# Relative-position logits: four heads interleaved, two heads a product, both query tiles in the second feed-forward job; queries and keys projected once and spread by 0/1 products

## The chip, the cores and the metric

One Trainium2 chip, eight cores, no communication between them. Each core runs the same program on its own tokens: batch element b and half of its 512 positions, 256 own query positions with a halo of 100 key positions beside them. The metric is device time in microseconds of the slowest of the eight cores, as a median over runs of the whole program. Profiles show one execution, on its slowest core.

## The reference

A macaron block on x of shape (4, 512, 128) in float32: half a mixture-of-experts feed-forward, attention with learned relative positions, half a feed-forward again, each behind a layer norm.

```python
x = x + 0.5 * ffn(layernorm(x))        # 8 experts, top 2, SwiGLU 128->352->128, and a shared expert 128->192->128
x = x + attn(layernorm(x))             # 16 heads of 8
x = x + 0.5 * ffn(layernorm(x))
# in attn:
logits = einsum('bhqd,bhkd->bhqk', q, k) / sqrt(8)
pos    = relative logits: q (unscaled) times rel_emb[h, 199 distances], added at distances within 99, -1e8 beyond
probs  = softmax(logits + pos); out = probs @ v, projected
```

By the reshape in the reference, the query rows that enter the relative logits are those of other tokens than the rows they are added to. The kernel calls them "afar": 256 more token rows for each core, which go through the first feed-forward and the norm as well.

## The kernel before, in words

The feed-forward is done in three jobs, each over 24 units of up to 128 hidden columns (`UNITS`, NU = 24). Job 0 has the afar tokens and the halo (356 columns), job 1 the own tokens (256 columns, first feed-forward), job 2 the own tokens again after attention. A unit costs TensorE six products on split operands (`up`, lines 950, 951, 954: high times high, low times high, high times low, for both w1 and w3), ScalarE a Silu (`hidden`, line 805), VectorE a product (line 687), GpSimd the weighting by the gate (`weigh`, line 540), and TensorE the float32 `down` product (line 987) five rounds later. `ffn_rounds` writes this as rounds, one unit a round; `all_steps` puts the other work of jobs 0 and 1 into chosen rounds by hand (`put`, `spread_out`). Every engine takes its own steps in the order of the one list `STEPS`, so a step that waits holds back all later steps of its engine. Products in banks 5 to 7 of PSUM share a ring of three (`free_bank`).

The relative logits go through memory. For each of two tiles of 128 queries (`qt`) and each pair of heads, `piece` (line 1029) multiplies the afar queries by the 199 distance embeddings on TensorE; ScalarE copies the 2 x 199 results into `rl` between paddings of -1e8 (line 870); SP writes `rl` to a scratch tensor `rel_rows` in device memory, row pitch `ROW + 1` (line 490), and reads it back with pitch `ROW` (line 500), sixteen query rows a transfer, into `band`, so that each row comes back shifted by one place against the one before: that turns distances into key positions. `rl` holds one tile at a time, so the second tile's copies wait for the first tile's writes to land. Tile 0's pieces lie in the late rounds of job 1, tile 1's (`late`) behind job 1, among the steps of the norm.

Queries and keys are held four times in a partition group of 32 (four heads of 8 rows, four copies: high and low parts against high and low parts), so that one product of 32 rows gives a split-precision logit. `proj` makes them in four products of 256 columns per kind (`wq`, `wk` come with the copies in them), ScalarE evicts each twice (`hi` and `lo`, lines 859 and 861) and VectorE joins the two (`combine`, line 702). Afar queries and halo keys are projected in job 1, own queries and keys (`q`, `k`, eight products) behind it.

Then `head_steps`: for each group of four heads `dot` (line 1050), `score` on VectorE (logits from PSUM plus `skew`, the view of `band` of this head, with the running maximum, line 723), `low` (subtract the maximum, line 731 on VectorE for even heads, line 561 on GpSimd for odd), `turn` (transposes, line 1063), `exp` (ScalarE, line 877), `pv` (line 1085), then the output projection and the norm of job 2. `score` of a tile's first head waits for all eight reads of that tile (`s_sk[qt]`). `warm` steps (line 915) are transposes with no use of their result.

## Time and profile before

| what | value |
|---|---|
| median of 3 runs | 199.38 us (199.36 to 200.68) |
| the profiled execution: its time, and the span of its slowest core | 199.16 us, 197.3 us (core 3) |
| spans of the eight cores | 193.6 to 197.3 us |
| busy: PE, DVE, ACT, POOL | 84%, 44%, 49%, 44% of the span |
| chain that ended last | PE 61%, DMA 17%, DVE 6%, ACT 5%, issue of transfers 5% |

The time lies 1.86 us above the span of the profiled execution, and the median 0.22 us above that execution. A time of instruction is given from the start of the span of core 3. A busy PE is not a PE at its peak: the records of matmuls overlap, and what one costs in a row of others is the distance between starts.

### The profile page before, as it was taken

The page shows a single profiled execution, that of the slowest core. Times are in us where ns is not written, and L with a number is a line of the kernel's source. Part 1 is how long each engine was busy: PE and PEld are TensorE (multiplying, and loading weights), DVE is VectorE, ACT ScalarE, POOL GpSimd, SP SyncE. Part 2 cuts the span into 40 slices and gives each one's busy share as a digit, 9 for nine tenths or more (in the row PEclk, how much of TensorE's full clock was granted, in tenths as well). Part 3 has the DMA queues.
Part 4 walks back from the last instruction along what each step waited for, and adds up shares of the span by engine and source line. Part 5 has one row for each costly group of instructions (what it writes and reads, how often), then busy time and mean ns, then how long its engine had stood idle before and what let it go on. Part 6 is the DMA issues. An engine that isn't in the chain of part 4 may idle for free.

```text
span 197.3 us, 3317 instructions; the slowest of 8 cores (193.6 to 197.3 us)
## 1 busy us (share of the span) xinstructions
PE 166.7 (84%) x1070; PEld 135.7 (69%) x1070; DVE 87.6 (44%) x285; ACT 96.5 (49%) x240; POOL 86.7 (44%) x117
## 2 busy tenths in 40 slices
PE   0396999999999999999899699019996789999993
PEld 0295988788887988879485455016765469899981
DVE  1428546648623554343324773036551037433330
ACT  3256457556453366778658455003352614554440
POOL 3283587584899284254220152015331010666560
PEclk9999699999999999999958979755596999999999
DMA  4999800000000000027399669930000000000000
GB/s 99 245 322 316 287 8 0 3 0 0 5 0 0 0 3 0 0 119 266 53 147 213 254 85 118 122 36 0 3 0 2 5 0 0 3 0 0 0 3 28
DMA packets 9361, 13.55 MB, mean 69 GB/s; under 512 B 1152, under 2 KB 7808, under 8 KB 9344
## 3 DMA queue, kind: packets, MB, share of 16 engines
q1 hardware_dynamic: 9056, 13.23, 29.3%
q8 instruction: 9, 0.15, 0.3%
q10 hardware_dynamic: 288, 0.11, 0.2%
q14 instruction: 8, 0.07, 0.1%
HBM read 9.44 MB, written 3.90 MB: 68 GB/s over the span
## 4 chain that ended last, share of the span: by engine, by line
PE 61%; DMA 17%; DVE 6%; ACT 5%; SPq 5%; issue 4%; POOL 1%; DVEq 0%; ACTq 0%; POOLq 0%
PE bank L987 16%; PE bank L950 10%; PE bank L951 9%; PE bank L954 9%; DMA band<-rel_rows 6%; DMA rel_rows<-rl 6%; DMA band<-w_in 4%; PE bank L1063 4%; PE bank L969 3%; PE bank L1085 2%; SPq L500 2%; PE bank L1029 2%; PE bank L1011 1%; PE bank L915 1%; SPq L477 1%
## 5 line engine op out<-in xcount | busy, mean ns | idle before, releaser
L540 POOL TENSOR_TENSOR g<-g,weight 128x256 f32<-128x256 f32 (+1 forms) x66 | 52.2, 812 | 44.2 <-DVE g L687 20.1
L950 PE MATMUL bank<-xhi,w_hi 128*128 128x256 f32 (+1 forms) x144 | 57.3, 398 | 3.0 <-DVE g L687 2.0
L687 DVE TENSOR_TENSOR g<-th,bank 128x256 f32<-128x256 f32 (+1 forms) x66 | 29.6, 453 | 46.3 <-ACT th L805 41.5
L805 ACT ACTIVATE th<-bank 128x256 f32<-128x256 f32 (+1 forms) x72 | 29.6, 411 | 40.4 <-PE bank L954 36.9
L987 PE MATMUL bank<-g,w 128*128 128x256 f32 (+1 forms) x144 | 46.8, 412 | 0.5 <-POOL g L540 0.4
L951 PE MATMUL bank<-xhi,w_lo 128*128 128x256 f32 (+1 forms) x144 | 44.1, 307 | 0.0
L954 PE MATMUL bank<-xlo,w_hi 128*128 128x256 f32 (+1 forms) x144 | 44.0, 306 | 0.0
L950 PEld LDWEIGHTS bank<-xhi,w_hi 128*128 128x128 f32 x144 | 28.1, 195 | 8.0 <-DVE g L687 2.5
L951 PEld LDWEIGHTS bank<-xhi,w_lo 128*128 128x128 f32 x144 | 28.2, 196 | 3.4 <-issue 0.2
L954 PEld LDWEIGHTS bank<-xlo,w_hi 128*128 128x128 f32 x144 | 28.1, 195 | 0.1
L877 ACT ACTIVATE g<-bank 128x256 f32<-128x256 f32 (+1 forms) x32 | 12.9, 436 | 25.5 <-PE bank L1063 24.9
L987 PEld LDWEIGHTS bank<-g,w 128*128 128x128 f32 x144 | 22.5, 189 | 2.4 <-POOL g L540 1.4
L561 POOL TENSOR_TENSOR weight<-weight,smax 128x328 f32<-128x328 f32 x8 | 6.5, 813 | 20.0 <-DVE smax L723 20.0
L1050 PE MATMUL bank<-k,q 32*128 32x228 f32 (+1 forms) x32 | 6.1, 466 | 10.3 <-DVE smax L723 10.3
L723 DVE CUSTOM_DVE_ANT_0 weight<-bank,band 128x328 f32<-128x328 f32 x16 | 7.4, 494 | 16.4 <-DMA band<-rel_rows 10.4
L527 POOL TENSOR_TENSOR rstd<-ve,mhalf 128x3 f32<-128x3 f32 (+2 forms) x6 | 4.2, 706 | 20.2 <-DVE ve L604 20.2
L1050 PEld LDWEIGHTS bank<-k,q 32*128 32x128 f32 x32 | 3.2, 219 | 13.1 <-issue 10.3
L561 POOL TENSOR_TENSOR sc<-sc,smax 128x228 f32<-128x228 f32 x8 | 4.8, 595 | 16.9 <-DVE smax L723 16.9
L969 PE MATMUL bank<-ident,spread 128*128 128x128 f32 x56 | 10.5, 283 | 0.0
L927 PE MATMUL bank<-ident,xn 128*128 128x128 f32 x7 | 2.0, 362 | 10.1 <-DVE xn L613 10.0
L1085 PE MATMUL bank<-g,v 128*32 128x128 f32 (+1 forms) x160 | 10.3, 331 | 0.2 <-ACT g L877 0.2
L779 ACT CAST w_hi<-band 128x384 fp32r<-128x384 f32 (+3 forms) x16 | 7.7, 505 | 4.9 <-DMA band<-w_in 4.9
(99 smaller groups left out, 232.2 us busy)
## 6 DMA issues: line engine op xcount, KB each, us to landing
rel_rows<-rl SPq DMA_DIRECT2D x4, 920.0 KB, 7.9
band<-rel_rows SPq DMA_DIRECT2D x9, 215.0 KB, 9.4
band<-w_in SPq DMA_DIRECT2D x10, 192.0 KB, 6.5
w<-w_in SPq DMA_DIRECT2D x2, 384.0 KB, 7.6
wide<-wide_in SPq DMA_DIRECT2D x1, 768.0 KB, 10.8
band<-w_in SPq DMA_DIRECT2D x2, 256.0 KB, 7.7
w<-w_in SPq DMA_DIRECT2D x1, 512.0 KB, 8.8
band<-w_in SPq DMA_DIRECT2D x2, 224.0 KB, 8.1
```

Source lines behind the costliest of these rows:

```text
L540: nc.gpsimd.tensor_tensor(gc[0:m, at, 0:w], g[0:m, n % G_RING, 0:w], weight[0:m, UNITS[u][0][0], 0:w], ALU.mult).then_inc(s_gc, 1)
L561: nc.gpsimd.tensor_tensor(at, at, smax[:, n % SMAX_RING:n % SMAX_RING + 1].broadcast_to(at.shape), ALU.subtract).then_inc(s_low[1], 1)
L687: nc.vector.tensor_tensor(to, th[0:m, n % TH_RING, 0:w], h3, ALU.mult).then_inc(s_g, 1)
L805: nc.scalar.activation(th[0:m, n % TH_RING, 0:w], bank[0:m, b1, c1:c1 + w], ACT.Silu).then_inc(s_th, 1)
L877: nc.scalar.activation(pT[:, n % PT_RING, 0:w], bank[:, TURN_BANK + n % 2, 0:w], ACT.Exp).then_inc(s_pT, 1)
L950: mm(out, hi_w[:, cols], hi_x, start=True, stop=False)
L951: mm(out, lo_w[:, cols], hi_x, start=False, stop=False)
L954: ins = mm(out, hi_w[:, cols], lo_x, start=False, stop=True)
L969: ins = nc.tensor.transpose(bank[:, b, i * P:(i + 1) * P], comb[:, i, e:e + 1].broadcast_to([P, P]), ident[:])
L987: mm(bank[:, Y_BANK, 0:w], w2[0:m, u, :], hidden, start=(u == 0), stop=(u == NU - 1)).then_inc(s_y, 1)
L1050: mm(bank[:, DOT_BANK + row, 0:count], q[r, j, qt * P:(qt + 1) * P], k[r, j, k0:k0 + count], start=True, stop=True).then_inc(s_s, 1)
L1085: ins = mm(bank[VW * row:VW * (row + 1), O_BANK[part], j * P:(j + 1) * P], v[0:m, kt, n % H, :], pT[0:m, n % PT_RING, kt * P:(kt + 1) * P] ...
```

## The change

Four things are changed.

1. **Queries and keys.** `proj` is one float32 product per kind with the plain weights (128 columns of `wide` instead of 512). ScalarE evicts the high part (`hi`), VectorE the rest (`lo`, product plus bias less `hi`). Then `pick`, two steps per kind: each makes two column groups with two products each, a 0/1 matrix times `hi` plus a 0/1 matrix times `lo`, which puts the four copies into their rows; one copy of 2 x 256 (or 2 x 100) columns evicts a step, on ScalarE for afar and q, on VectorE for k and halo. The 0/1 matrices come from device memory (`pick_in`, 128 x 2048), through ScalarE copies in job 0 (`pick_of`); ScalarE also scales `wk` once.
2. **Two heads a product.** `relr` is spread out with zeros so that a `piece` is one product of 128 rows and 400 columns instead of two of 32 rows and 200 columns (four more VectorE steps in job 0).
3. **Four heads interleaved.** `rl`, `rel_rows` and `band` hold four heads in neighbouring elements. A write takes four heads (3680 bytes a partition) instead of eight; a read has 16 x 4 runs of 4 x width elements instead of 16 x 16 runs of width. The copy of a piece writes, and `score` reads, every fourth element.
4. **Order.** All sixteen pieces, two a round, lie in rounds 37 to 44 (`end + 8` on) of jobs 0 and 1; tile 1's copies wait for the tile-0 write of the same four heads. The steps ahead of them (`add`, `stat`, `scale`, `turned`, gate spreading) are up to four rounds earlier. SP issues all eight writes, then all sixteen reads. Halo keys and values follow in rounds 41 to 47; `warm` steps stand in the last five rounds and where the late pieces stood. `join` runs one round earlier for the later units. `low` computes maximum less score (both engines with one tensor_scalar) and `exp` has scale -1.

```diff
-        for ahead in (3, 0):
+        for ahead in (4, 3, 0):
...
-                if ahead and len(UNITS[down_u]) > 1:
+                if ahead == (4 if down_u > NU // 2 else 3) and len(UNITS[down_u]) > 1:
...
-    afar = combining([("proj", "afar", j) for j in range(NJ)])
-    afar = afar[:-3] + [("piece", 0), ("piece", 1)] + afar[-3:] + [("piece", m) for m in range(2, PAIRS)]
-    spread_out(afar, rounds, end + 8, 2 * NU - 2)
...
+        (end + 2, ("scale", 2)), (end + 4, ("turned", 0)), (end + 5, ("proj", "afar")),
+        (end + 7, ("pick", "afar", 0)), (end + 7, ("pick", "afar", 1)))
+    put(*[(end + 8 + m // 2, ("piece", m)) for m in range(2 * PAIRS)])
+    put((end + 12, ("proj", "halo")), (end + 16, ("pick", "halo", 0)), (end + 17, ("pick", "halo", 1)), (end + 18, ("v", 0)))
+    for i in range(2 * NU, 2 * NU + DOWN_LAG):
+        rounds[i].append(("warm", 3, DOT_BANK, 2 * NU - 3))
...
-    steps += combining([("proj", what, j) for j in range(NJ) for what in ("q", "k")]) + [("v", 1), ("warm", 5, DOT_BANK)]
+    steps += [("proj", "q"), ("proj", "k"), ("warm", 2, DOT_BANK)]
+    steps += [("pick", what, half) for half in range(2) for what in ("q", "k")] + [("v", 1), ("warm", 3, DOT_BANK)]
...
-            return (heads[:, pair // 4, pair % 4, :, QL:QL + NREL],
-                    bank[:, misc_bank("piece", m), 0:2 * RW].rearrange("p (t r) -> p t r", t=2)[:, :, 0:NREL])
+            return (rl[:, j, QL:QL + NREL, row:row + 2].rearrange("p w r -> p r w"),
+                    bank[:, misc_bank("piece", m), 0:2 * RW].rearrange("p (r w) -> p r w", r=2)[:, :, 0:NREL])
...
+                for j in range(NJ):
+                    sp.wait_ge(s_rl, qt * PAIRS + 2 * j + 2)
+                    dst = bass.AP(scratch.tensor, scratch.offset + qt * QS + j * 4 * QP, [[ROW + 4, P], [1, 4 * QP]])
+                    sp.dma_start(dst, rl[:, j].rearrange("p q r -> p (q r)")).then_inc(s_rw[qt][j], 16)
+            sp.wait_ge(s_neg, len(CLEAR_AT))
+            for qt in range(QT):
                 for written in s_rw[qt]:
                     sp.wait_ge(written, 16)
...
-                                  [[ROW, GROUP], [QP, H], [1, width]])
+                                  [[ROW, GROUP], [4 * QP, NJ], [1, 4 * width]])
...
-                                               skew[qt][:, h, :], 1.0, -3e38, ALU.add, ALU.max,
+                                               skew[qt][:, h // 4, :, h % 4], 1.0, -3e38, ALU.add, ALU.max,
...
-                    act.wait_ge(s_rw[m // PAIRS - 1][m % PAIRS // 4], 16)
+                    act.wait_ge(s_rw[m // PAIRS - 1][m % PAIRS // 2], 16)
...
+            def pick(what, half):
+                b = free_bank("pick", what, half)
+                n, w = PROJS.index(("proj", what)), projected(what, half).shape[-1]
+                pe.wait_ge(s_pick_of, NJ)
+                pe.wait_ge(s_lo, n + 1)
+                for a in range(2):
+                    out, of = bank[:, b, a * w:(a + 1) * w], pick_of[:, int(what in ("k", "halo")), 2 * half + a]
+                    mm(out, of[:, 0, :], hi[:, n % 2, 0:w], start=True, stop=False)
+                    ins = mm(out, of[:, 1, :], lo[:, n % 2, 0:w], start=False, stop=True)
+                ins.then_inc(s_pick, 1)
...
-                for a in range(2):
-                    ins = mm(bank[:, b, a * RW:(a + 1) * RW], q_afar[r, j + a, qt * P:(qt + 1) * P], relr[r, j + a, :], start=True,
-                             stop=True)
-                ins.then_inc(s_r, 1)
+                mm(bank[:, b, 0:2 * RW], q_afar[:, j, qt * P:(qt + 1) * P], relr[:, j, row:row + 2, :], start=True,
+                   stop=True).then_inc(s_r, 1)
```

## Rows read from the trace of the kernel before

**Rows 1.** The page's chain that ended last, shares of the span by line.
```profile
PE bank L987 16%; PE bank L950 10%; PE bank L951 9%; PE bank L954 9%; DMA band<-rel_rows 6%; DMA rel_rows<-rl 6%; DMA band<-w_in 4%; PE bank L1063 4%; PE bank L969 3%; PE bank L1085 2%; SPq L500 2%; PE bank L1029 2%; PE bank L1011 1%; PE bank L915 1%; SPq L477 1%
```

**Rows 2.** Timeline, first score of tile 1: start, duration, instruction, idle before.
```profile
131.55 0.50 DVE L723 CUSTOM_DVE_ANT_0 weight<-bank,band 128x328 f32<-128x328 f32 x1 [10.38 <-DMA band<-rel_rows]
```

**Rows 3.** Timeline of SP from 60 us on: transfers issued, the logits' round trip.
```profile
86.64 4.30 SPq L490 DMA_DIRECT2D rel_rows<-rl  x2
95.22 5.07 SPq L500 DMA_DIRECT2D band<-rel_rows  x8
100.34 2.30 SPq L490 DMA_DIRECT2D rel_rows<-rl  x2
114.30 5.03 SPq L500 DMA_DIRECT2D band<-rel_rows  x8
```

**Rows 4.** Windows over the attention: us, busy by engine, PEclk, DMA share, GB/s.
```profile
103.00:111.70 8.70, 7.38 (x30) 4.60 (x29) 4.16 (x10) 6.71 (x16) 0.00 (x0) 0.86 1.08 260
111.70:121.20 9.50, 8.54 (x72) 4.98 (x72) 7.26 (x41) 4.10 (x12) 4.37 (x8) 0.82 0.72 91
121.20:131.50 10.30, 2.27 (x28) 1.21 (x28) 0.00 (x0) 1.40 (x5) 0.39 (x1) 0.73 0.99 101
131.50:143.00 11.50, 10.59 (x61) 7.23 (x62) 7.56 (x32) 3.57 (x8) 4.88 (x6) 0.50 0.01 1
```

**Rows 5.** Windows over writes alone (86 to 90) and reads alone (122 to 126).
```profile
86.00:90.00 4.00, 4.00 (x32) 3.13 (x30) 1.17 (x3) 3.46 (x10) 1.46 (x3) 1.00 0.62 238
...
122.00:126.00 4.00, 1.47 (x21) 0.71 (x20) 0.00 (x0) 1.29 (x4) 0.00 (x0) 0.98 1.17 117
```

**Rows 6.** The chain in time, rounds of job 1: start, us, what.
```profile
80.74 0.40 PE bank L1029 x4
...
82.04 0.43 PE bank L987 x2
82.47 0.43 PE bank L1011 x2
83.61 0.43 PE bank L987 x2
```

**Rows 7.** Timeline, ScalarE in a round of job 1 with two copies.
```profile
84.84 0.39 ACT L805 ACTIVATE th<-bank 128x256 f32<-128x256 f32 x1 [0.20 <-PE bank L954]
...
85.66 0.89 ACT L870 COPY rl<-bank 128x398 f32<-128x398 f32 x2 [0.44 <-PE bank L1029]
```

**Rows 8.** The chain in time, end of job 1: last join, last downs.
```profile
93.05 0.41 ACT weight L833
...
94.36 1.34 PE bank L987 x4
```

**Rows 9.** Timeline from the end of job 1 to the first score.
```profile
95.72 0.37 ACT L837 COPY yT<-bank 128x256 f32<-128x256 f32 x1 [1.57 <-PE bank L987]
...
98.94 1.13 DVE L613 TENSOR_SCALAR xn<-x,mv,rstd 128x128 f32<-128x128 f32 x2 [0.88 <-POOL rstd L527]
...
101.70 0.64 PE L1003 MATMUL bank<-ident,xn 128*128 128x128 f32 x2
...
102.38 0.37 ACT L846 COPY xnT_keys<-bank 128x256 f32<-128x256 f32 x1
...
102.98 6.20 PE L1011 MATMUL bank<-xnT_keys,wide 128*128 128x256 f32 x16
104.18 0.47 ACT L859 ACTIVATE hi<-bank,small 128x256 fp32r<-128x256 f32 x1 [1.44 <-PE bank L1011]
...
111.67 0.38 DVE L723 CUSTOM_DVE_ANT_0 sc<-bank,band 128x228 f32<-128x228 f32 x1
```

**Rows 10.** Timeline: the widest ScalarE copy out of PSUM.
```profile
138.49 0.59 ACT L885 COPY oT<-bank 128x512 f32<-128x512 f32 x1
```

**Rows 11.** Groups by line and shape from 96 to 132 us: count, busy us, mean ns.
```profile
L723 DVE CUSTOM_DVE_ANT_0 sc<-bank,band 128x228 f32<-128x228 f32 x16 | 5.6, 388 | 2.2 <-PE bank L1050 2.2
...
L723 DVE CUSTOM_DVE_ANT_0 weight<-bank,band 128x328 f32<-128x328 f32 x2 | 0.9, 496 | 10.4 <-DMA band<-rel_rows 10.4
```

More of the change, by code:

```diff
@@ L88 @@
 ROW = H * QP
[L89 removed]
+QS = P * (ROW + 4)
 QW = NREL + GROUP
@@ L346, in build_program @@
         w1 = band[:, 0:WUP]; w3 = band[:, WUP:2 * WUP]
-        skew = [band[:, BAND_AT[qt]:BAND_AT[qt + 1]].rearrange("p (h w) -> p h w", h=H) for qt in range(QT)]
+        skew = [band[:, BAND_AT[qt]:BAND_AT[qt + 1]].rearrange("p (j w r) -> p j w r", j=NJ, r=4) for qt in range(QT)]
         small = sb("small", [P, SMALL_AT[-1]])
-        gate, part, bq, bk, tri = (small[:, c0:c1] for c0, c1 in zip(SMALL_AT, SMALL_AT[1:]))
+        gate, part, bqk, tri, rows_of = (small[:, c0:c1] for c0, c1 in zip(SMALL_AT, SMALL_AT[1:]))
         tri = tri.rearrange("p (a b) -> p a b", a=E)
@@ L861, in proj, with pick @@
-                nc.scalar.activation(lo[:, n % 2, 0:w], at, ACT.Identity, scale=scale_lo,
-                                     bias=bias_lo[:, j:j + 1]).then_inc(s_lo, 1)
+                nc.scalar.activation(hi[:, n % 2, 0:w], bank[:, misc_bank("proj", what), 0:w], ACT.Identity,
+                                     bias=bqk[:, 0:1] if what in ("q", "afar") else bks[:, 0:1]).then_inc(s_hi, 1)
+            def pick(what, half):
+                if not PICK_BY_VECTOR[what]:
+                    act.wait_ge(s_pick, PICKS.index(("pick", what, half)) + 1)
+                    nc.scalar.copy(*picked_move(what, half)).then_inc(s_picked[0], 1)
@@ L1046, in dot @@
                 if row == 0:
-                    pe.wait_ge(s_qk, PROJS.index(("proj", "k", j)) + 1)
+                    for what in ("q", "k", "halo"):
+                        pe.wait_ge(*picked(what, j // 2))
                 if n >= ROWS_OF_HEADS:
```

216 lines of the change are left out of this document (117 added, 99 removed).

## The prediction

> **What bounds the kernel now.** I read the chain that ended last first. By line it is mostly TensorE's feed-forward products, but the round trip of the relative logits, which computes nothing, is in it with 12% of the span: 6% `rel_rows<-rl`, 6% `band<-rel_rows` [rows 1]. The timeline of VectorE says where: the first score of tile 1 starts at 131.55 us after 10.38 us of idle time that a read of `rel_rows` ended [rows 2]. SP's timeline says why so late: tile 1's two writes leave at 100.34 and just after, behind job 1, tile 1's reads only at 114.30 [rows 3]. The windows complete it: from 121.2 to 131.5 every engine is nearly idle (PE 2.27 of 10.30 us, VectorE none), and in the 11.5 us after it TensorE's granted clock is 0.50, the lower of its levels, 1.2 GHz [rows 4]. Rounds of job 1, by contrast, have TensorE filled: one takes 1.14 us without additions (82.04 to 83.61 less the 0.43 us of the float32 projection between) [rows 6].
>
> So the forecast hangs on one event, the first score of tile 1. All of tile 0's scores lie before it, job 2 behind it, and its place is the later of two: VectorE free from tile 0, and tile 1's reads landed.
>
> **The change, part by part.**
>
> *TensorE in job 1.* A down product of 0.43 and six products of 256 columns make a round, so one of those is (1.14 - 0.43)/6 = 0.118 us. Four piece products of 200 columns took 0.40 [rows 6], 0.10 each; a product of 400 columns is 0.18, at the rate of the former. Removed: four afar projections, 1.72; eight pieces of two products, 1.60; four halo projections, about 0.24 each, 0.96. Added: one afar projection 0.43, eight pick products 0.94, sixteen pieces 2.9, one halo projection 0.24, eight halo pick products of 100 columns, about 0.10 each, 0.8. Net +1.0 us, on the path.
>
> *ScalarE in those rounds.* Silu 0.39 and two copies 0.89 [rows 7] make 1.28 us; TensorE needs 1.14 + 0.36 = 1.50. So the copies are covered, with 0.2 us a round to spare; a round with a join (0.41 [rows 8]) is over by that much, in two or three of eight rounds, and four units in flight take it up. The copies of tile 1 now wait for the write of the same heads four rounds (6 us) earlier. Behind that wait stand ScalarE's Silus and, through them, TensorE. Writes alone moved 238 GB/s on average with their start [rows 5]; 471 KB is 2.0 us at that, against one write each 1.50 us, so the fourth is late by 2 us of the 6, less its 2 us of start. I take zero, at most 3 us.
>
> *Steps made earlier* (adds and statistics in one round, the scale three rounds earlier): the same instructions, on VectorE in a lump of about 2 us; four units in flight cover one lump of some two rounds. Zero; up to 1 us if not. The additions of job 0 (five ScalarE copies, four VectorE products, 0.7 MB more loaded, at most 0.6 us each) go one to a round beside rounds that TensorE sets: zero.
>
> *End of job 1.* In the trace the last join stands at 93.05 and the last downs at 94.36 [rows 8], behind ScalarE's halo evictions. These go, and the join is one round earlier: about -1.3. With +1.0 from above, the copy `yT` at 95.72 [rows 9] moves to 95.4.
>
> *The norm.* From `yT` to the projections: 102.98 - 95.72 = 7.26 us. The scaled rows are ready at 98.94 + 1.13 = 100.07, their transpose runs at 101.70 [rows 9]: late pieces stand before it on TensorE. Those are gone, warm transposes remain; -1.6 (ends: -1.6 and 0, if twenty warm transposes at the lower clock fill the gap). Projections start at 95.4 + 5.66 = 101.1.
>
> *Projection to first score.* Before: 111.67 - 102.98 = 8.69 us, a chain of sixteen ScalarE evictions of 0.47 and more [rows 9]. After: projection 0.43, high part 0.47, low parts of q and k 0.48 each on VectorE (nearest row: the former's 0.47), picks 0.47, two evictions of 512 columns on VectorE at 0.69 (ScalarE has 0.59 [rows 10]), values 0.42, and some 0.1 us at each of seven hand-overs: 4.7 us. Bounds 4 and 6. The first score of tile 0 comes at 105.8 instead of 111.67, and its scores take 9.5 us as in [rows 4]: VectorE is free at 115.4.
>
> *The reads.* Round 41 ends at 82.47 + 0.43 = 82.9 before [rows 6]. By then the change has done ten pieces (1.8), the afar projection, picks and the halo projection (1.6) instead of four projections and two pieces (2.12): 84.2. Three more rounds of 1.50 and the last copy: 89.6; the first read leaves at 90.0, not 95.22 [rows 3], and all sixteen follow without waiting for pieces. Bytes by the access patterns: 1.39 MB for tile 0, 1.76 MB for tile 1. Rate: reads alone moved 117 GB/s [rows 5]. From the first issue to the score tile 1 took 131.55 - 114.30 = 17.25 us [rows 2, 3], which is 15.0 at that rate and 2.2 to begin and end. So tile 0 has landed at 90.0 + 2.2 + 11.9 = 104.1, ahead of its first score, and tile 1 at 119.1, *behind* VectorE at 115.4. The wait shrinks from 10.4 to 3.7 us. Bounds for the rate: no gain from runs four times as long (117), or the 238 GB/s of the writes, with which tile 1 has landed at 105.4 and the wait is gone. I take 117: reads of 16 destination rows are far below the writes of 128 rows in the same run [rows 5], and the shape of 16 rows stays.
>
> Here the pages pull two ways. The Trainium skill, in "DMA: Bandwidth & Descriptors", section "Why small descriptors are slow (HBM only)", puts a fixed cost on each descriptor; by it alone the longer runs would lift the rate and the case with 105.4 would be the sum. "SBUF — State Buffer", section "Door 1: The DMA port swizzle", lets 16 partitions reach 4 of 16 ports, about 109 GB/s; by that the rate stays. The trace's 117 GB/s is nearer to the second.
>
> *Strided elements.* `score` now reads `skew` at every fourth element, and the copies write `rl` so. No row has such an access on this path. Rows without it: 0.388 us for 228 elements and 0.496 for 328 [rows 11], 1.08 ns an element. Bounds: no cost, or a doubled element. I take no cost, since every row near it is without stride and none shows a cost, and keep the other as a rival.
>
> *GpSimd's* `low` becomes a one-tensor operation; between a gain of 0.3 us in each of four heads a tile and the same loss, zero, beside VectorE's scores.
>
> *From the first score of tile 1 to the end*: 197.3 - 131.55 = 65.75 us, unchanged steps. The 11.5 us of the lower clock held 10.59 us of busy PE [rows 4]; at the full clock up to 5.3 would go. The idle time ahead becomes short, but the window of tile 0's scores, dense as it is, was granted only 0.82. I take -1.5, ends 0 and -5.3.
>
> **Sum.** Tile 1's first score moves from 131.55 to 119.1, -12.45; clock -1.5; so 199.16 - 13.95 = 185.2 for the profiled execution. The median lies 0.2 higher: 185.4 us. The projection and norm terms do not count twice: they move VectorE to 115.4, which the reads cover. If the reads were faster, that term would decide.
>
> **The rivals.**
>
> *Reads no longer gate* (longer runs at the writes' rate, or an earlier last piece). Tile 1 starts at 115.4, -16.15 - 1.5: 181.7. For it: four times fewer, longer packets. Against it: the 117 GB/s of [rows 5].
>
> *Strided elements cost double.* Copies at 0.45 us for 398 elements become about 0.79, ScalarE needs 0.39 + 1.58 = 1.97 a round against TensorE's 1.50: eight rounds, with joins, about +5, which moves the first read too. Scores of tile 1: 16 x 328 x 1.08 ns = 5.7 us more VectorE time, of which its idle time there (11.5 - 7.56 [rows 4]) hides most, +2. Tile 0's 3.9 us fall into the wait for the reads. 185.4 + 7 = 192.4. "SBUF — State Buffer", in the section named above, speaks against this change here: cache lines of 16 bytes, with a penalty for each access that crosses into a new one, and every fourth float32 is on a new one. The same note calls a stride of 4 float32 free, and no row before shows either.
>
> *Slower than before, by the same mechanism further on.* With each added element time, the copies (16 x 398 x 0.86 ns = 5.5 us) and the scores (16 x 228 + 16 x 328 elements, 9.6 us) cost 15.1 us together, some 3 of them under cover. The gain of 14 us is eaten at a factor of about 2.1 if nothing else hides them; at a factor of three it would be 30.2 - 3 over 185.4, 212 us. For it: both sit on engines that every head passes. Against: VectorE's scores have idle time in both tiles.
>
> *The early copies wait for writes.* If a write landed later than the 6 us of four rounds, ScalarE would hold job 1: 3 us, 188.4. Against: 238 GB/s with the start included [rows 5].
>
> *The change does not do what it says:* tile 1's reads would have to leave behind tile 0's scores as before. The order of the queue excludes that; what remains is a gain of the projections alone, hidden behind the reads, 199. Nearly nothing.
>
> **How the numbers follow.** Forecast with its bounds (reads gate, 182 to 189, the wait for writes with it): 0.62, at 185.4. Reads no longer gate: 0.12, 178 to 182. Strides double: 0.19, 189 to 195. Slower by strides: 0.04. Hardly any effect: 0.03. The range from 180.5 to 193 leaves out some half of the cases below it and the last quarter of the doubled strides, with the two small ones less than 2 in 10. A difference below 1% can't be told from none here (about 2 us). Faster by over 1%: 0.93; within 1%: 0.03; slower by over 1%: 0.04.
>
> **What would show it.** The first reads issue near 90 us and all writes before them; the first score of tile 0 near 106, of tile 1 near 119, with an idle time of some 4 us that a read ends. If VectorE goes from tile 0 to tile 1 without that idle time, the rate of the reads was wrong. `score` at 0.39 and 0.50 us, copies at 0.45: strides are free; if longer, they are not, and the rounds of job 1 with pieces, 1.50 us here, will say what the copies cost. ScalarE idle before a copy, ended by a transfer, would be the wait for writes. A granted clock of 0.50 after 119 would take the 1.5 us back. The forecast fails most if the strided accesses are dear.

## The result, and the profile after

The changed kernel takes **191.8 us** (median of 4 runs, 190.35 to 193.25) where the kernel before took 200.0 beside it (4 runs, 199.36 to 201.51): a ratio of 0.957, 95% interval 0.952 to 0.962. Faster, as forecast, but 6.4 us above the 185.4 that was forecast. The profiled execution took 192.32 us, its span 190.5 (core 1). Ratios leave out disturbed executions (here the one of 193.25 us), and where the profiled execution was one (the two kernels that add 36 warm transposes to another arrangement of the heads), its rows are read from single cores whose granted clock was 1.00 through tile 0's scores.

The round trip has left the chain that ended last. This is the page's share of the span by line, the answer to [rows 1]:

```profile
PE bank L1020 16%; PE bank L983 10%; PE bank L987 9%; PE bank L984 9%; PE bank L1105 7%; DMA band<-w_in 4%; PE bank L1002 4%; PE bank L1127 3%; PE bank L1092 2%; ACT rl L901 2%; DVE weight L740 1%; PE bank L1071 1%; PE bank L1054 1%; DVE sc L740 1%; PE bank L948 1%
```

`rel_rows<-rl` and `band<-rel_rows`, 12% before, are no longer listed. Newcomers are the copy `rl` and the products of the scores (L1092) with 2% each, and VectorE's scores (L740) with 1% and 1%; the transposes behind the scores (L1105), listed before with 4% as L1063, have 7%. SP's timeline (start, us, engine, line, transfer) answers to [rows 3]:

```profile
79.96 13.65 SPq L500 DMA_DIRECT2D rel_rows<-rl  x8
93.79 10.04 SPq L511 DMA_DIRECT2D band<-rel_rows  x16
```

All eight writes stand in one line, then all sixteen reads, without tile 0's work between them: tile 1's last read is on its way at 103.8, where before its first left at 114.30. VectorE's timeline holds the events that the forecast hung on, the first two rows of tile 0 and the first of tile 1 (last bracket: the idle time before, and what ended it); the last answers to [rows 2]:

```profile
109.93 0.55 DVE L740 CUSTOM_DVE_ANT_0 sc<-bank,band 128x228 f32<-128x228 f32 x1 [0.28 <-PE bank L1092]
...
119.11 0.56 DVE L740 CUSTOM_DVE_ANT_0 sc<-bank,band 128x228 f32<-128x228 f32 x1 [1.63 <-PE bank L1092]
...
122.98 0.74 DVE L740 CUSTOM_DVE_ANT_0 weight<-bank,band 128x328 f32<-128x328 f32 x1 [1.35 <-PE bank L1092]
```

The 10.38 us that a read ended are gone. What ends the idle time is a product of TensorE, first ahead of the thirteenth of tile 0's sixteen scores (119.11) and again ahead of tile 1's first. The former of these waits stood in the kernel before too, in the same place:

```profile
119.32 0.40 DVE L723 CUSTOM_DVE_ANT_0 sc<-bank,band 128x228 f32<-128x228 f32 x1 [1.80 <-PE bank L1050]
```

The windows of the changed kernel say why (us, busy by engine with instructions, granted clock, DMA share, GB/s; the answer to [rows 4]):

```profile
96.00:109.00 13.00, 10.85 (x79) 9.24 (x78) 4.41 (x13) 4.31 (x8) 2.15 (x5) 1.00 1.01 139
109.00:119.70 10.70, 9.06 (x57) 5.40 (x54) 8.69 (x35) 2.98 (x9) 2.85 (x6) 0.72 0.98 123
119.70:122.00 2.30, 2.30 (x22) 1.12 (x20) 1.93 (x8) 1.39 (x4) 0.95 (x2) 0.50 0.00 0
...
122.00:128.00 6.00, 6.00 (x46) 3.64 (x38) 4.57 (x13) 2.01 (x6) 1.23 (x2) 0.50 0.00 0
128.00:135.00 7.00, 5.11 (x49) 3.21 (x48) 5.75 (x20) 3.09 (x7) 2.32 (x4) 0.79 0.01 2
```

The reads' packets are over at 119.7, and the third window moves nothing; the last read counts as landed at 120.8 (issued at 103.2, 17.6 us to its landing). By then the granted clock is 0.50, the lower of its two levels (1.2 GHz), and TensorE, busy the whole of 119.7 to 128, has become the engine that the others wait for. In job 1 it is ScalarE (its timeline, the answer to [rows 7]):

```profile
79.66 0.43 ACT L825 ACTIVATE th<-bank 128x256 f32<-128x256 f32 x1
79.98 1.59 ACT L901 COPY rl<-bank 128x398 f32<-128x398 f32 x2
81.34 0.44 ACT L825 ACTIVATE th<-bank 128x256 f32<-128x256 f32 x1
81.66 1.60 ACT L901 COPY rl<-bank 128x398 f32<-128x398 f32 x2
83.02 0.45 ACT L825 ACTIVATE th<-bank 128x256 f32<-128x256 f32 x1
```

No row carries a bracket: ScalarE has no idle time, a round is 1.68 us long (81.34 - 79.66), and two copies take 1.59 instead of 0.89. And the groups of VectorE and ScalarE by shape (count, busy us, mean ns of one; the answer to [rows 11]) show one cause under both:

```profile
L740 DVE CUSTOM_DVE_ANT_0 weight<-bank,band 128x328 f32<-128x328 f32 x15 | 10.7, 748 | 5.5 <-PE bank L1092 5.5
L740 DVE CUSTOM_DVE_ANT_0 sc<-bank,band 128x228 f32<-128x228 f32 x16 | 8.3, 559 | 2.0 <-PE bank L1092 1.9
...
L901 ACT COPY rl<-bank 128x398 f32<-128x398 f32 x16 | 12.8, 915 | 0.1
```

The same scores took 496 and 388 ns. An element at every fourth place costs.

### The profile page after: what moved, and what is told of

Its sections match the earlier page's. It is cut to its first block, busy times and chain, and to the rows that moved or that the text cites. A ratio compares the mean times of both kernels' runs of the same rounds, so it can differ in the third digit from the quotient of the medians.

```text
span 190.5 us, 3337 instructions; the slowest of 8 cores (185.7 to 190.5 us)
## 1 busy us (share of the span) xinstructions
PE 165.6 (87%) x1090; PEld 136.7 (72%) x1090; DVE 96.5 (51%) x279; ACT 94.6 (50%) x221; POOL 85.8 (45%) x117
## 4 chain that ended last, share of the span: by engine, by line
PE 68%; DVE 8%; issue 8%; ACT 5%; DMA 4%; SPq 3%; POOL 2%; DVEq 0%; ACTq 0%; POOLq 0%
PE bank L1020 16%; PE bank L983 10%; PE bank L987 9%; PE bank L984 9%; PE bank L1105 7%; DMA band<-w_in 4%; PE bank L1002 4%; PE bank L1127 3%; PE bank L1092 2%; ACT rl L901 2%; DVE weight L740 1%; PE bank L1071 1%; PE bank L1054 1%; DVE sc L740 1%; PE bank L948 1%
## 5 line engine op out<-in xcount | busy, mean ns | idle before, releaser
L549 POOL TENSOR_TENSOR g<-g,weight 128x256 f32<-128x256 f32 (+1 forms) x66 | 53.7, 832 | 42.8 <-DVE g L697 17.6
L983 PE MATMUL bank<-xhi,w_hi 128*128 128x256 f32 (+1 forms) x144 | 56.4, 392 | 3.3 <-DVE g L697 2.3
L697 DVE TENSOR_TENSOR g<-th,bank 128x256 f32<-128x256 f32 (+1 forms) x66 | 29.5, 452 | 45.2 <-ACT th L825 42.7
L1020 PE MATMUL bank<-g,w 128*128 128x256 f32 (+1 forms) x144 | 47.5, 415 | 0.1
L908 ACT ACTIVATE g<-bank 128x256 f32<-128x256 f32 (+1 forms) x32 | 13.4, 437 | 18.0 <-PE bank L1105 17.1
L740 DVE CUSTOM_DVE_ANT_0 weight<-bank,band 128x328 f32<-128x328 f32 x16 | 11.3, 747 | 5.5 <-PE bank L1092 5.5
L901 ACT COPY rl<-bank 128x398 f32<-128x398 f32 x16 | 12.8, 915 | 0.1
L570 POOL TENSOR_SCALAR weight<-weight,smax 128x328 f32<-128x328 f32 x8 | 4.9, 613 | 14.7 <-DVE smax L740 14.7
L960 PE MATMUL bank<-ident,xn 128*128 128x128 f32 x7 | 1.9, 351 | 10.7 <-DVE xn L623 10.6
L1127 PE MATMUL bank<-g,v 128*32 128x128 f32 (+1 forms) x160 | 11.0, 359 | 0.0
L948 PE MATMUL bank<-ident 128*128 128x128 f32 x77 | 10.6, 274 | 0.0
L570 POOL TENSOR_SCALAR sc<-sc,smax 128x228 f32<-128x228 f32 x8 | 3.8, 475 | 14.9 <-DVE smax L740 14.9
## 6 DMA issues: line engine op xcount, KB each, us to landing
sc<-pick_in SPq DMA_DIRECT2D x1, 1024.0 KB, 11.7
```

What stands on the lines that cost most here:

```text
L549: nc.gpsimd.tensor_tensor(gc[0:m, at, 0:w], g[0:m, n % G_RING, 0:w], weight[0:m, UNITS[u][0][0], 0:w], ALU.mult).then_inc(s_gc, 1)
L697: nc.vector.tensor_tensor(to, th[0:m, n % TH_RING, 0:w], h3, ALU.mult).then_inc(s_g, 1)
L740: nc.vector.tensor_tensor_reduce(scored(n), bank[:, DOT_BANK + n % ROWS_OF_HEADS, 0:count], skew[qt][:, h // 4, :, h % 4], 1.0, -3e38, ALU ...
L901: nc.scalar.copy(*piece_move(m)).then_inc(s_rl, 1)
L908: nc.scalar.activation(pT[:, n % PT_RING, 0:w], bank[:, TURN_BANK + n % 2, 0:w], ACT.Exp, scale=-1.0).then_inc(s_pT, 1)
L983: mm(out, hi_w[:, cols], hi_x, start=True, stop=False)
```

## The experiments

The theory after the result: the earlier reads give the gain, as forecast, and three costs eat part of it: the stride, the warm transposes between the last downs of job 1, and the lower granted clock behind the first scores. The main rival: the reads were not the point, and the gain is that of the shorter chain of projections. A second one: the clock is a consequence of the strides and no cost of its own. Kernels that ran on one chip share their runs of the kernel before; between chips the ratios are compared.

**Reads late again.** The changed kernel, with one wait on SP:

```diff
                 for written in s_rw[qt]:
                     sp.wait_ge(written, 16)
+                if qt:
+                    sp.wait_ge(s_sc, 6)
```

> The changed kernel, but tile 1's eight reads wait for the sixth score of tile 0, so they leave 3 to 3.5 us after the first score, about where they left before the change (2.6 us after it). If the earlier reads are what the change gains by, the wait is back: reads leave near 113.2, land 15 to 17 us later, first score of tile 1 near 128 to 130.5 instead of 123.0, and the time is 196.5 to 199, nearly that of before. Rival: the gain is that of the shorter chain of projections and the work removed; then the time stays below 194.

Measured: 200.29 us, ratio 1.0006 (0.9953 to 1.0059). The gain is gone, within an interval of about 1 us either way. Tile 1's first read left 3.5 us behind tile 0's first score (112.33 against 108.80), where the changed kernel has it 11.0 us ahead (98.94 against 109.93). VectorE's first score of tile 1 in this kernel (core 4):

```profile
129.06 0.73 DVE L742 CUSTOM_DVE_ANT_0 weight<-bank,band 128x328 f32<-128x328 f32 x1 [8.31 <-DMA band<-rel_rows]
```

The wait is back with its releaser, a read, and its place is inside what was expected. The time came out 1.3 us above the expected range because of what lies behind it; the windows of this kernel (core 4) from the first score of tile 0 on:

```profile
108.80:120.50 11.70, 10.43 (x60) 6.18 (x60) 9.69 (x40) 3.88 (x11) 3.31 (x7) 0.59 0.61 83
120.50:129.00 8.50, 3.16 (x38) 1.52 (x36) 0.25 (x2) 2.04 (x6) 0.48 (x1) 0.90 0.80 95
129.00:145.00 16.00, 14.07 (x83) 9.22 (x83) 10.37 (x32) 4.77 (x10) 3.67 (x6) 0.50 0.00 1
```

All of tile 1's scores ran at 0.50, with TensorE busy for 3.16 of the 8.5 us ahead of them, and from that first score to the end it took 198.6 - 129.06 = 69.5 us, where the changed kernel's slowest core took 190.5 - 122.98 = 67.5. So the rival falls: without tile 1's early reads all the rest of the change (fewer projections, half the pieces, a first score of tile 0 at 108.8) gains nothing that can be measured. That holds for this kernel with its strides: how much they eat, the next runs say, but none of them has late reads without strides, so what the rest is worth by itself isn't shown. The same run answers the question of the rate: with tile 1's reads alone in the queue, their runs four times as long as before, 15.9 to 16.7 us passed on the eight cores from the first issue to the last landing, and 16.3 to 17.8 in the kernel before: longer runs did little.

**Copies without a stride.** The four heads of a group are written side by side, not interleaved (the paddings with them):

```diff
-            return (rl[:, j, QL:QL + NREL, row:row + 2].rearrange("p w r -> p r w"),
+            return (rl[:, j].rearrange("p q r -> p (q r)").rearrange("p (r q) -> p r q", r=4)[:, row:row + 2, QL:QL + NREL],
```

> The changed kernel with one edit: the copy of a piece writes its 2 x 199 elements side by side instead of every fourth element (paddings likewise), with the same sizes, transfers and waits. The values of the relative logits land in the wrong places, so this kernel leaves out the interleaving of the values and is for its time alone. Theory A, strided elements are dear: the copy goes from 0.91 us back to about 0.50, rounds of job 1 with pieces from some 1.67 us to 1.50, job 1 ends 1.3 to 2 us earlier, and all behind it too; about 190 us against 191.8. Rival B, ScalarE has room in those rounds and something else (the order of the steps, the warm transposes) makes job 1 longer: the copy is shorter but job 1 ends within 0.5 us of where it did; 191.5.

Measured: 189.97 us, ratio 0.956 (0.954 to 0.958); the changed kernel run again on another chip (below) 0.963. ScalarE's copies, and the first rounds of job 1 that hold them:

```profile
79.63 0.38 ACT L825 ACTIVATE th<-bank 128x256 f32<-128x256 f32 x1
80.24 0.88 ACT L901 COPY rl<-bank 128x398 f32<-128x398 f32 x2 [0.23 <-PE bank L1071]
81.14 0.38 ACT L825 ACTIVATE th<-bank 128x256 f32<-128x256 f32 x1
81.75 0.89 ACT L901 COPY rl<-bank 128x398 f32<-128x398 f32 x2 [0.22 <-PE bank L1071]
```

A copy takes 0.50 us again, a round 1.51 (81.14 - 79.63), just the 1.50 of the forecast, and ScalarE waits for TensorE's pieces. Between the two copies `yT` lie 32.8 us instead of 34.7: the stride of the copies is worth 1.9 us there. The end shows at most 1.3 of it: the interval of the changed kernel's first measurement, 0.952 to 0.962, takes in all of 0.956. The granted clock was at 0.50 from about 110 on for 7 to 20 us (core 2: 111.9 to 132.4), and from the first score of tile 0 to that of tile 1 it took 13.05 us (107.29 to 120.34), as with the strided copies (109.93 to 122.98). Time won in job 1 reached tile 0, but not all of it the end.

**Scores without a stride.** VectorE reads `skew` side by side:

```diff
-                                               skew[qt][:, h // 4, :, h % 4], 1.0, -3e38, ALU.add, ALU.max,
+                                               skew[qt].rearrange("p j w r -> p j (w r)").rearrange("p j (r w) -> p j r w", r=4)[:, h // 4, h % 4, :], 1.0, -3e38, ALU.add, ALU.max,
```

> The changed kernel with one edit: score reads its relative logits side by side instead of every fourth element, from the same interleaved array, so each head adds wrong values (the pairing of logits and positions is what is changed); same sizes, transfers and waits. Theory A: score goes from 0.56 and 0.75 us to 0.39 and 0.50; the stretch from the first score of tile 0 to that of tile 1 falls from 13.0 to about 11, tile 1's part by 2 more; about 188 us. Rival C, TensorE at its lower clock sets the attention part and VectorE's scores lie beside it: score is shorter, but the stretch stays within 0.7 us; 191 us or more.

Measured: 187.98 us, ratio 0.946 (0.940 to 0.952). The groups:

```profile
L740 DVE CUSTOM_DVE_ANT_0 weight<-bank,band 128x328 f32<-128x328 f32 x16 | 7.3, 496 | 7.9 <-PE bank L1092 7.9
L740 DVE CUSTOM_DVE_ANT_0 sc<-bank,band 128x228 f32<-128x228 f32 x16 | 5.7, 392 | 3.2 <-PE bank L1092 3.2
```

The scores are back at the 0.50 and 0.39 us of [rows 11]. VectorE's idle time before them grew from 7.5 to 11.1 us, all of it ended by TensorE: of the 6.6 us by which their busy time fell (11.3 for all sixteen of the longer ones and 8.3, less 13.0) about half, 3.6, turned into waiting for TensorE at the lower clock. The stretch from the first score of tile 0 to that of tile 1 fell to 12.24 us (core 2) from 13.05, little more than the rival allowed and far from the theory's 11. The granted clock was at 0.50 there too (111.8 to 128.9 us on core 2), so it is no consequence of the strides. What is left shows from tile 1 on: 29.7 us from its first score to job 2, against 31 to 33.

**No warm transposes in the tail of job 1.**

```diff
-    for i in range(2 * NU, 2 * NU + DOWN_LAG):
-        rounds[i].append(("warm", 3, DOT_BANK, 2 * NU - 3))
```

> The changed kernel without the warm transposes of the last five rounds of job 1 (fifteen transposes with no use of their result). Theory E, they stand between the last down products when GpSimd is already done, 0.33 us a round: job 1 ends 1.0 to 1.5 us earlier, and all behind it; 190.6 us. Rival F, they keep TensorE's granted clock up: without them the norm and the projections run at 0.5 for a part and the time is the same or 1 us longer; 191.8 to 193 us.

Measured: 189.91 us, ratio 0.957 (0.954 to 0.960). Job 1, `yT` to `yT`, took 33.4 us instead of 34.7; the end shows nothing of that against the changed kernel's 0.957, and 1.2 us against its 0.963. On all eight cores the granted clock stayed at 1.00 between the end of job 1 and the first scores, so the rival falls: it stayed up there without these transposes. In the changed kernel's timeline of TensorE the fifteen transposes stand between the downs like this:

```profile
95.10 0.60 PE L1020 MATMUL bank<-g,w 128*128 128x256 f32 x2
95.53 0.49 PE L948 MATMUL bank<-ident 128*128 128x128 f32 x3
95.86 0.60 PE L1020 MATMUL bank<-g,w 128*128 128x256 f32 x2
96.29 0.49 PE L948 MATMUL bank<-ident 128*128 128x128 f32 x3
96.62 0.60 PE L1020 MATMUL bank<-g,w 128*128 128x256 f32 x2
```

Two downs take 0.43 us (95.53 - 95.10), three transposes 0.33, and GpSimd's last weighted `g` was done at 96.36 (95.64 and 0.72 us): the downs behind that stood apart for the transposes alone.

**No interleaving at all** (`LACED = 1`; heads one after the other in `rl`, in the scratch rows and in `skew`, four times as many runs a read). Of the same form is the kernel with two heads interleaved, further down:

```diff
-QS = P * (ROW + 4)
+LACED = 1
+QS = P * (ROW + LACED)
...
-        rl = sb("rl", [P, NJ, QP, 4])
+        rl = sb("rl", [P, H // LACED, QP, LACED])
...
-                                  [[ROW, GROUP], [4 * QP, NJ], [1, 4 * width]])
+                                  [[ROW, GROUP], [LACED * QP, H // LACED], [1, LACED * width]])
...
-                                               skew[qt][:, h // 4, :, h % 4], 1.0, -3e38, ALU.add, ALU.max,
+                                               skew[qt][:, h // LACED, :, h % LACED], 1.0, -3e38, ALU.add, ALU.max,
```

> The changed kernel without the interleaving: heads one after the other in rl, rel_rows and band as before the change, so copies and scores are side by side and reads have runs of about 860 bytes again; order, projections and two heads a product stay. Theory A: the gains of the two single edits add up as far as the reads allow: first read near 92 us, 27 us until tile 1 has landed (117 GB/s whatever the run), tile 1's first score near 119 instead of 122 to 123; about 187 us. Rival D, long runs make the reads faster, and that paid for the strides: reads take longer than in the changed kernel, tile 1's first score waits for them until after 122; 191 us or more.

Measured: 188.73 us, 0.949 of the kernel before on its chip, without an interval. Interleaving four heads, a part of the change that was to spare DMA runs, seems to cost more than it gives; the pair further down without the warm transposes of the tail has intervals for it. The groups of this kernel, with the releasers of the idle time:

```profile
L741 DVE CUSTOM_DVE_ANT_0 weight<-bank,band 128x328 f32<-128x328 f32 x16 | 7.4, 495 | 8.9 <-PE bank L1093 6.1 <-DMA band<-rel_rows 2.6
L741 DVE CUSTOM_DVE_ANT_0 sc<-bank,band 128x228 f32<-128x228 f32 x16 | 5.6, 390 | 4.2 <-PE bank L1093 3.1 <-DMA band<-rel_rows 1.1
L902 ACT COPY rl<-bank 128x398 f32<-128x398 f32 x16 | 7.1, 496 | 0.9 <-PE bank L1072 0.7
```

Here reads appear among the releasers: on three of the eight cores, the slowest among them, a read ended the wait for tile 1's first score. Quick scores alone didn't do that: in the kernel above TensorE ended that wait on every core.

**The changed kernel again**, with the next three on one chip.

> The changed kernel as it is, to stand beside the others on the same chip: 190 to 192 us. In its trace, if the lower granted clock is what eats the gains of the single edits, the attention part (first score to job 2) is again longest on the cores with the longest stretch at 0.5.

Measured: 191.23 us, ratio 0.963 (0.960 to 0.965). From the first score to job 2 it took longest, 45.9 and 46.3 us, on the two cores with the longest time at 0.50 in that stretch (20.5 and 23.9 us), and 44.0 to 44.6 us on the others (13.6 to 17.1), as expected.

**Both: no interleaving, no warm transposes in the tail.**

> Both edits that shortened a stage: heads one after the other in memory, and no warm transposes in the last five rounds of job 1. Theory A and E together, if gains add: 1 to 1.5 us under the plain layout alone, 187 to 187.5 us. Rival G, the attention part runs at the lower granted clock for a stretch that begins at the first scores and whose length takes back what comes earlier: 188.5 us, with a first score 1.3 us earlier than in the plain layout and an end that is not.

Measured: 187.99 us, ratio 0.943 (0.936 to 0.949). Job 1 took 31.6 us: 34.7 - 1.9 - 1.3 = 31.5, so the two costs add there. The time lies between the two that were expected. Against the kernel that only lacks the tail's transposes, 0.957 (0.954 to 0.960), the intervals are apart: interleaving four heads costs some 2.8 us of 200 there.

**The same with 36 warm transposes among the heads of tile 0** (into a bank whose contents nothing uses by then):

```diff
+HEAD_WARM = (6, 6, 3, 3)
...
         for half in range(2):
+            if g < 4:
+                steps.append(("warm", HEAD_WARM[g], 7, -1))
             steps += aside.get((g, half), [])
```

> The former kernel with 36 warm transposes more, among the products of tile 0's four groups of heads (6 to 3 in each half of a group), 4 us of TensorE time at the full clock in a stretch of 11 us in which it waits for scores. Rival G, the granted clock falls at the first scores because TensorE waits there: with the transposes it stays at 1.0 through most of tile 0 and tile 1 on most cores, the first score of tile 1 comes 1 to 2 us earlier and job 2 3 to 5 us earlier; 183 to 185 us, as the fastest cores of the plain layout had it (177 to 181 us of span). Theory A alone, the strides were all that was lost: the transposes only lengthen TensorE's queue; 188 to 190 us.

Measured: 186.42 us, ratio 0.936 (0.932 to 0.940), 1.4 us above the range that was expected, and the intervals of this kernel and the one without them overlap. The granted clock stayed at 1.00 through tile 0's scores on all eight cores, the first of all these kernels in which it did. And cores part. VectorE's first score of tile 1 on core 0, then on core 5:

```profile
114.41 0.50 DVE L744 CUSTOM_DVE_ANT_0 weight<-bank,band 128x328 f32<-128x328 f32 x1 [1.07 <-PE bank L1098]
```

```profile
119.84 0.50 DVE L744 CUSTOM_DVE_ANT_0 weight<-bank,band 128x328 f32<-128x328 f32 x1 [3.61 <-DMA band<-rel_rows]
```

Core 0 has a span of 177.0 us, core 5 of 186.1; in the other three executions too the cores lie 6.6 to 6.8 us apart. With the scores quick and the clock up, the reads are what is late next on four cores, as the forecast had them; on the other four TensorE is. The reads aren't all of it: core 6 had its last read as late (119.8) and a span of 181.7, and its granted clock stayed at 1.00 behind the wait, where core 5's fell to 0.50 from 121.8 to 132.0.

**Two heads interleaved** (`LACED = 2`), everything else as in the change.

> The changed kernel with two heads interleaved instead of four: copies write and scores read every second element (8 bytes apart), runs of reads are half as long. If a stride costs only from one element in 16 bytes on, the copy takes 0.50 us and score 0.39 and 0.50 us, as side by side; if every stride costs, 0.6 to 0.7, 0.45 and 0.6.

Measured: 186.8 us, two runs (186.58 and 187.02), no interval; the changed kernel on the same chip 191.23. The groups:

```profile
L741 DVE CUSTOM_DVE_ANT_0 weight<-bank,band 128x328 f32<-128x328 f32 x16 | 7.3, 495 | 7.9 <-PE bank L1093 7.9
L741 DVE CUSTOM_DVE_ANT_0 sc<-bank,band 128x228 f32<-128x228 f32 x16 | 5.6, 390 | 3.2 <-PE bank L1093 3.2
L902 ACT COPY rl<-bank 128x398 f32<-128x398 f32 x16 | 7.5, 524 | 0.8 <-PE bank L1072 0.7
```

A stride of 8 bytes costs the scores nothing and the copies 28 ns; one of 16 bytes costs 559 against 390, 748 against 495, 915 against 496. The cost isn't in striding but in how far. The reads' runs are half as long here, but on six of the eight cores TensorE ended the wait for tile 1's first score, not a read.

**The clock alone**: the changed kernel with the 36 warm transposes, strides and tail left in.

> The changed kernel with nothing but the 36 warm transposes added. If the lower granted clock behind the first scores costs TensorE what it looks like, the stretch from the first score of tile 0 to that of tile 1 falls from 13.0 us to about 11 and the time to 189.5 (188.8 to 190.3). Rival: VectorE's strided scores (0.56 us for each of sixteen, with low parts between them) set that stretch; then it stays near 12.5 and the time at 191 to 192.

Measured: 190.27 us, ratio 0.951 (0.945 to 0.956), against 0.957 and 0.963 of the changed kernel: 1.2 to 2.4 us less, the smaller of these within the intervals. Its windows over tile 0's scores and tile 1's (core 2), and under them the changed kernel's own core 3, whose clock fell least of its eight:

```profile
110.70:122.00 11.30, 10.93 (x110) 8.26 (x109) 10.10 (x41) 3.95 (x12) 3.80 (x8) 1.00 0.71 94
122.00:137.30 15.30, 12.75 (x143) 8.42 (x141) 12.76 (x40) 6.99 (x18) 4.29 (x7) 1.00 0.01 2
```

```profile
109.10:119.70 10.60, 9.36 (x72) 5.58 (x72) 10.01 (x40) 4.26 (x12) 3.51 (x8) 0.84 0.84 105
119.70:135.10 15.40, 13.15 (x144) 8.67 (x143) 12.83 (x40) 7.03 (x18) 4.59 (x8) 1.00 0.00 1
```

Both answers are partly right. At the full clock VectorE is busy for 10.1 of the 11.3 us of tile 0: with strided scores the stretch can't fall much further, so the rival holds there. But it does fall from the 13.05 us of core 1. On four of the eight cores a read ended what wait was left before tile 1's first score (0.8 to 1.4 us), with the strides still in. Core 3 of the changed kernel says the same without any edit: 10.6 us, and a span of 185.7 where core 1 has 190.5.

**The three repairs together**: two heads interleaved, no transposes in the tail, 36 in tile 0.

> The three separate repairs together: two heads interleaved instead of four, no warm transposes in the last rounds of job 1, 36 warm transposes spread over tile 0's heads. If strides, tail transposes and the lower clock were three separate costs, they add: 186.8 us (two heads interleaved) - 1.3 (tail) - 1.6 (what the warm transposes gave the plain arrangement) = 183.9, range 183 to 185. Rival: tile 1's reads gate once TensorE is quicker, as they did on three cores of the plain arrangement: then no better than 186 to 187, with idle time of VectorE before tile 1 that a read ended.

Measured: **184.37 us**, ratio 0.918 (0.913 to 0.924), the quickest kernel here, 4 to 5% below the changed one; the sum of the single costs had given 183.9. Its windows (core 0) over the scores of tile 0, those of tile 1 and the rest up to job 2, and its first score of tile 1:

```profile
106.60:117.40 10.80, 10.80 (x111) 8.23 (x109) 7.40 (x40) 3.95 (x12) 3.81 (x8) 1.00 0.89 120
117.40:130.00 12.60, 11.41 (x129) 7.67 (x127) 9.24 (x40) 6.42 (x16) 4.31 (x7) 1.00 0.01 1
130.00:144.00 14.00, 10.15 (x114) 7.40 (x112) 4.20 (x18) 5.44 (x13) 1.73 (x3) 1.00 0.01 2
```

```profile
117.45 0.50 DVE L744 CUSTOM_DVE_ANT_0 weight<-bank,band 128x328 f32<-128x328 f32 x1 [1.35 <-DMA band<-rel_rows]
```

On this core the clock is 1.00 throughout, and the last to arrive is a read, the bound that the forecast had named. So it is on three of the eight cores, the one with the longest span among them; on the other five TensorE ended the wait, of about 1.07 us.

**The same with reads that follow one another aimed at far apart partitions**, to see whether that bound gives way:

```diff
-                for a in range(P // GROUP):
+                for a in (0, 4, 1, 5, 2, 6, 3, 7):
```

> The kernel with the three repairs, with each tile's eight reads issued in the order 0, 4, 1, 5, 2, 6, 3, 7, so that reads that follow one another land in far apart partitions. If the way into the partitions of one read sets the rate, 118 to 150 GB/s rises to 160 or more and tile 1 lands 2 to 3 us sooner; the time is then up to 2 us below that of the same kernel in the plain order. Rival: the rate is that of the memory and the queue, whatever the order; then the same time within 1% and the same rate.

Measured: 185.58 us, ratio 0.924 (0.918 to 0.931), the intervals overlapping: no gain. The packets moved at 127 to 154 GB/s by core, against 124 to 151 in the plain order. The rival holds as far as the order goes: it isn't what limits them. What does is not shown.

## Why the prediction was right in direction and 6 us off

Its steps against the changed kernel's slowest core, in us of the span; 185.2 less the 1.86 around the span is a forecast of 183.3:

| step | forecast | measured |
|---|---|---|
| first read leaves | 90.0 | 93.79 |
| last `yT` | 95.4 | 98.97 |
| norm, to the projections | 5.66 | 104.48 - 98.97 = 5.51 |
| projections to first score | 4.7 (4 to 6) | 109.93 - 104.48 = 5.45 |
| first score of tile 0 | 105.8 | 109.93 |
| VectorE free from tile 0 | 115.4 | 122.98 - 1.35 = 121.63 |
| tile 1's reads landed | 119.1 | 120.8 |
| first score of tile 1 | 119.1, a read last | 122.98, TensorE last |
| from there to the end | 65.75 - 1.5 = 64.25 | 67.52 |
| span | 183.3 | 190.5 |

The miss of 7.2 us is 3.9 in the place of that score and 3.3 behind it.

*What held.* That the end hangs on the first score of tile 1, that its reads gated it before and that the queue's order lets them leave earlier: putting them back puts the whole time back. So do the norm, the chain of projections within its bounds (its terms as listed add up to 4.8, not 4.7), and the additions of job 0 (its `yT` on the eight cores lies at 62.1 to 64.8 us, and at 61.2 to 63.5 when the kernel ran again, before at 61.4 to 63.4: at most a microsecond). The early copies never waited for a write: ScalarE has no idle time there. The reads' rate stayed near the 117 GB/s taken, 139 and 123 in two windows, though their runs are four times as long, and the kernel with late reads says that the length of the runs did little for it: the case with 105.4 did not come. Of the two rules weighed there this is the one of the Trainium skill's "SBUF — State Buffer", section "Door 1: The DMA port swizzle", which gives about 109 GB/s for 16 partitions. The rates here are of that size but above it, 117 GB/s and more, and the measurement decides.

*The step that failed: "I take no cost, since every row near it is without stride and none shows a cost".* Rows without a stride can't speak for one. Measured, the copies rose from 0.50 to 0.92 us and made ScalarE the bound of the rounds that hold them (1.68 us, not 1.50): the first read left 29.5 us behind job 0's `yT`, and 26.1 with the copies dense, where the forecast had 90.0 - 63.4 = 26.6. So that row's 3.8 us are the copies, some 2.9 more than the forecast had, and 0.9 us of a later end of job 0 (64.3 against 63.4 on the cores compared). At the end of job 1, where the rounds behind have caught some of it up, the copies account for 1.9 of the 3.6 us. The scores rose by 0.17 and 0.25 us each, 16 x 0.17 + 16 x 0.25 = 6.7 us of VectorE. Taken back together they are worth 191.23 - 186.8 = 4.4 us. The rival that had this cost, 192.4, gave nearly the time measured, and its kind of price is confirmed; that it came so near is partly luck, as it lacked the terms below and had the copies too dear: they cost 1.9 where it had 5. It had two copies right (1.58, measured 1.59), but the next Silu begins before the second copy has ended, so a round takes 1.68 us and not the 1.97 of durations added up. The note weighed there, in the section "Door 1: The DMA port swizzle" of the Trainium skill's "SBUF — State Buffer", says that two accesses must fall into a line of 16 bytes for the full rate. With float32 at every second place they do, and that is nearly free here (28 ns a copy); at every fourth they don't, and that is dear. Its other sentence, which calls 4 float32 a free stride, does not agree with these runs; the measurement decides.

*The term that was not in the sum:* fifteen warm transposes between the last downs, 1.3 us of job 1. They are a line of the diff; the part on the end of job 1 counted only the join.

*The clock, "I take -1.5":* the term stands behind tile 1's first score, and there it nearly came with the strides taken out. From that score to the end the kernel with scores side by side took 186.19 - 121.61 = 64.6 us (core 2), against 65.75 before and 64.25 in the forecast, with 7.3 us at the lower clock up to job 2 where the kernel before had 14.8. In the changed kernel the cores with as little of the lower clock (4 and 6, 7 us) took 66.2, so tile 1's strided scores are some 1.7 us; the slowest, with 11.3 us at the lower clock, took 67.52. What the forecast left as it was is the clock ahead of that score. It took tile 0's 9.5 us from [rows 4], where these scores were granted 0.82; the changed kernel needed 121.63 - 109.93 = 11.7. The lower clock lasts from 113.8 to 130.9 us on the slowest core. It falls while TensorE waits for VectorE between tile 0's first scores, as in this row of its timeline,

```profile
110.64 0.34 PE L1092 MATMUL bank<-k,q 32*128 32x228 f32 x1 [0.88 <-DVE smax L740]
```

and in the stretch at 0.50 that follows it is TensorE that is waited for (1.63 and 1.35 us in VectorE's rows above). Warm transposes that fill those waits keep it at 1.00 through tile 0 and give 1.2 to 2.4 us in the changed kernel, the smaller of these within the intervals.

*And the gate:* "reads gate" was false for the changed kernel. Its reads landed 1.7 us later than forecast, but VectorE was free 6.2 us later, and TensorE's product came later still; on no core did a read end the wait. It was close: with the clock held up a read ended it on four cores, and with all three repairs on three of eight. That kernel's 184.4 us lie 1 us under the forecast, which had none of the three costs. Why the reads land early on some cores and late on others (110.6 to 119.8 us in the kernel without interleaving and with 36 warm transposes, 23.1 to 30.6 us behind the first issue) stays open; it was not tried by itself.

The ledger from 191 to 184.4 us: strides 4.4, tail 1.3, clock 1.2 to 2.4, together 6.9 to 8.1; measured by the ratios, 0.957 or 0.963 less 0.918 of 200 us, 7.8 to 9.0. The first of these rests on two runs, and job 1 alone showed that parts add exactly; whether all three do at the end is not shown to better than a microsecond.

## What to carry to other kernels

When a transfer gates a stage, ask first what stands ahead of it in its queue: moving the issue of tile 1's reads by some 14 us against tile 0's first score was worth the whole gain here, and the same kernel with that one thing undone gained nothing. An access pattern that the trace before doesn't show needs a price of its own, put into the sum and not only into a rival, the more so when both ends of the buffer pay it: four heads interleaved took 4.4 us more than two, whose copies and scores were within 28 ns of those without a stride. And after a wait is taken away, look at the granted clock of the stretch that follows and at who waits for whom in it; time won upstream (1.9 us in job 1) can be lost there.

## What the runs showed of the hardware

- ScalarE's copy of 398 elements from PSUM into float32 at a stride of 4, 8 and 16 bytes: 496, 524 and 915 ns. VectorE's score with its second operand read so: 390, 390, 559 ns for 228 elements and 495, 495, 748 for 328.
- ScalarE's instructions overlap here: a strided copy lasts 0.92 us by its row, yet two take 1.59. The distance between starts is what adds up, not the duration.
- Reads of 16 rows into 16 partitions each moved 117 to 144, 124 to 166 and 127 to 142 GB/s (by core, over both tiles) with runs of about 860, 1720 and 3440 bytes, the last 122 to 151 when the same kernel ran again. The ranges overlap: neither the length of the run nor the order of the reads is seen to set the rate.
- In the changed kernel the granted clock fell to 0.50 on all eight cores 2.5 to 4.1 us behind the first score, on the slowest one while TensorE waited for VectorE between products; before the change it fell there on all eight cores too. With 36 transposes there that compute nothing it held at 1.00 through tile 0 on all cores of two kernels, and on all but one of the kernel with the three repairs, in either order of its reads.
- GpSimd's one-tensor `low` took 613 and 475 ns where the two-tensor form, with the same shapes, took 813 and 595. It lies beside VectorE's scores, and nothing at the end shows it.
